# Spreading a rounded feed-forward over more steps of the attention that hides it

**Profiler page.** The page is one execution under the profiler, slowest core; times in us unless marked ns, Lnnn a source line. Parts: engine busy times, 40 slices in busy tenths (PEclk is TensorE's granted clock), DMA queues, the critical chain, the costliest instruction groups (busy, mean ns, idle before and its releaser), DMA issues. The chain is left out here.

```text
span 2265.3 us, 42128 instructions
## 1 busy us (share of the span) xinstructions
PE 1955.6 (86%) x15723; PEld 1379.9 (61%) x15723; DVE 1636.8 (72%) x3055; ACT 1242.1 (55%) x2103; POOL 969.3 (43%) x961
## 2 busy tenths in 40 slices
PE   3489999999999996699999999999999986957668
PEld 2346565565655664487777777777887863534446
DVE  3387787777787764588899999898888875533354
ACT  0256565565655652386676777676777752212222
POOL 0166656657566661285667776633333200000000
PEclk7699999999999997798899999899999987987879
DMA  1300000000000003744444444444544500015500
GB/s 49 78 27 14 14 14 27 13 15 14 14 27 1 1 1 101 81 122 107 118 116 109 111 109 100 94 111 106 127 109 111 142 2 1 0 48 129 133 0 7
DMA packets 83075, 141.66 MB, mean 63 GB/s; under 512 B 25680, under 2 KB 63656, under 8 KB 78156
## 3 DMA queue, kind: packets, MB, share of 16 engines
q1 hardware_dynamic: 78566, 120.18, 22.2%
q10 hardware_dynamic: 4326, 19.02, 3.0%
HBM read 111.43 MB, written 27.75 MB: 61 GB/s over the span
## 5 line engine op out<-in xcount | busy, mean ns | idle before, releaser
L1048 DVE CUSTOM_DVE_ANT_0 attn_prob<-attn_score,heads_bias 100x1444 f32<-100x1444 f32 x256 | 424.2, 1657 | 104.3 <-PE attn_score L843 102.1
L971 ACT ACTIVATE attn_prob<-attn_prob,attn_nmax 100x1444 f32<-100x1444 f32 x256 | 383.8, 1499 | 146.7 <-DVE attn_nmax L1048 139.7
L1363 POOL TENSOR_TENSOR attn_acc<-attn_acc,attn_z 121x400 f32<-121x400 f32 (+2 forms) x352 | 366.1, 1040 | 71.2 <-ACT attn_z L1526 24.0
L853 PEld LDWEIGHTS attn_ring<-k_ident,attn_prob 100*121 100x121 f32 (+1 forms) x3072 | 377.5, 192 | 27.4 <-issue 6.5
L1519 ACT ACTIVATE attn_z<-attn_score,attn_bias 121x400 f32<-121x400 f32 (+2 forms) x416 | 246.2, 592 | 255.8 <-PE attn_score L1400 252.8
L853 PE MATMUL attn_ring<-k_ident,attn_prob 100*121 100x100 f32 (+1 forms) x3072 | 376.3, 274 | 0.1
L1400 PE MATMUL attn_score<-attn_Q,attn_kT 128*121 128x400 f32 (+2 forms) x832 | 355.0, 510 | 19.4 <-DVE attn_rm L1584 16.1
L1411 PE MATMUL attn_av<-attn_z,attn_V 121*128 121x400 f32 (+2 forms) x832 | 357.9, 515 | 0.0
L1588 DVE SCALAR_TENSOR_TENSOR attn_rm<-attn_score,attn_bias,attn_rm 121x400 f32<-121x400 f32 (+2 forms) x384 | 242.6, 632 | 149.3 <-ACT attn_z L1519 145.0
L784 POOL TENSOR_TENSOR attn_pT<-attn_pT,heads_GT 121x400 f32<-121x400 f32 x216 | 221.1, 1040 | 149.0 <-ACT attn_pT L964 148.7
L964 ACT COPY attn_pT<-attn_ring 121x400 f32<-121x400 f32 x408 | 198.1, 489 | 99.6 <-PE attn_ring L853 91.7
(11 more groups left out here) (422 smaller groups left out, 2790.9 us busy)
## 6 DMA issues: line engine op xcount, KB each, us to landing
heads_stack<-keyparts SPq DMA_DIRECT2D x192, 270.8 KB
keyparts<-heads_kparts SPq DMA_DIRECT2D x16, 1083.0 KB, 5.4
heads_keys<-ctxT ACTq DMA_DIRECT2D x14, 722.0 KB, 6.3
attn_kT<-ctxT SPq DMA_DIRECT2D x10, 722.0 KB, 9.5
attn_V<-in_ctx SPq DMA_DIRECT2D x10, 665.5 KB
ctxT<-attn_ctxT SPq DMA_DIRECT2D x8, 722.0 KB, 3.3
attn_ctx<-in_ctx SPq DMA_DIRECT2D x8, 665.5 KB
heads_Q<-queries SPq DMA_DIRECT2D x16, 225.0 KB
```

The lines of the kernel that those rows point to most:

```text
L853: i_ = nc.tensor.transpose(ps[0:kc, x * T:(x + 1) * T], prob[:, s % NP, c0:c0 + kc], ident[0:T, 0:T])
L971: nc.scalar.activation(p, p, ACT.Exp, bias=nmax[:, n % 2, h_:h_ + 1], scale=-1.0, accum_out=den[:, n % 2, h_:h_ + 1]).then_inc(prob_ready, 1)
L1048: v.tensor_tensor_reduce(prob[:, s % NP, :], s_ps[0:T, 0:S2], bias[n % 2][:], 1.0, FLT_MAX, ALU.add, ALU.min, nmax[:, n % 2, h_:h_ + 1]).t ...
L1363: nc.gpsimd.tensor_tensor(a[0:kc, :], a[0:kc, :], zz[0:kc, c, :], ALU.add).then_inc(summed, 1)
```

**Timings so far.**

| | us |
|---|---|
| median of 3 runs (2258.64 to 2268.04) | 2261.88 |
| profiled execution, its own time | 2267.29 |
| its span | 2265.3 |
| TensorE matmul busy in the span | 1955.6 |
| VectorE busy | 1636.8 |
| ScalarE busy | 1242.1 |
| GpSimd busy | 969.3 |
| 1200 to 1300 us: TensorE / VectorE busy | 90.60 / 92.53 |
| the same: ScalarE / GpSimd busy | 69.44 / 69.10 |

**Task.**

```python
# attention of layer 1, per batch
attn = jax.nn.softmax(logits, axis=-1)
attn = attn * group_prob[:, None, :, :]
out = jnp.einsum('bhqk,bhkd->bhqd', attn, v)
...
# feed-forward of layer 1: D = 128, I = 352
def fp4_quant_dequant(x):
    xb = x.reshape(shape[:-1] + (shape[-1] // BLOCK, BLOCK))
    scale = jnp.max(jnp.abs(xb), axis=-1, keepdims=True) / 6.0
    scale = jnp.maximum(scale, jnp.float32(1e-12))
    xn = xb / scale
    idx = jnp.searchsorted(_MID, jnp.abs(xn))
    q = _GRID[idx] * jnp.sign(xn) * scale
    return q.reshape(shape)
gate = fp4_linear(x, w_gate)
y = fp4_linear(x, w_up)
h = jax.nn.silu(gate) * y
return fp4_linear(h, w_down)
```

**Patch.** Where a turn falls to "ava" in place of "vav", VectorE empties one bank and ScalarE two, with a GpSimd multiplication for each of ScalarE's; steps 2 and 4 of a block join 0, 8 and 10 in this. The nine roundings of the tokens go from 3+3+3 operations at offsets 10 to 12 to 2+3+2+2 at 10 to 13. Those of the products go from 3+2+2+2 at 16 to 19 to 2+2+2+2+1 at 18 to 22. The stages after move back by two or three steps.

```diff
         def shares(s):
-            if s < B * H and s % H in (0, 8, 10):
+            if s < B * H and s % H in (0, 2, 4, 8, 10):
...
         for u in range(B):
-            for what, offset in (("T", 13), ("A", 14), ("U", 15), ("H", 20), ("F", 21), ("S", 29), ("Q", 35)):
+            for what, offset in (("T", 15), ("A", 16), ("U", 17), ("H", 23), ("F", 24), ("S", 32), ("Q", 37)):
...
-                        if tail(s, 24) is not None:
-                            rstd(tail(s, 24), 1)
+                        if tail(s, 27) is not None:
+                            rstd(tail(s, 27), 1)
...
                             apply(tail(s, 10), 0)
-                            round_tokens(tail(s, 10), (0, 1, 2))
-                        if tail(s, 11) is not None:
-                            round_tokens(tail(s, 11), (3, 4, 5))
-                        if tail(s, 12) is not None:
-                            round_tokens(tail(s, 12), (6, 7, 8))
-                        for offset, ops in ((16, (0, 1, 2)), (17, (3, 4)), (18, (5, 6)), (19, (7, 8))):
+                        for offset, ops in ((10, (0, 1)), (11, (2, 3, 4)), (12, (5, 6)), (13, (7, 8))):
+                            if tail(s, offset) is not None:
+                                round_tokens(tail(s, offset), ops)
+                        for offset, ops in ((18, (0, 1)), (19, (2, 3)), (20, (4, 5)), (21, (6, 7)), (22, (8,))):
                             if tail(s, offset) is not None:
                                 round_products(tail(s, offset), ops)
-                        if tail(s, 22) is not None:
-                            moments(tail(s, 22), 1)
-                        if tail(s, 26) is not None:
-                            apply(tail(s, 26), 1)
-                        if tail(s, 36) is not None:
-                            next_parts(tail(s, 36), (0, 1))
-                        if tail(s, 37) is not None:
-                            next_parts(tail(s, 37), (2, 3))
+                        if tail(s, 25) is not None:
+                            moments(tail(s, 25), 1)
+                        if tail(s, 29) is not None:
+                            apply(tail(s, 29), 1)
+                        if tail(s, 38) is not None:
+                            next_parts(tail(s, 38), (0, 1))
+                        if tail(s, 39) is not None:
+                            next_parts(tail(s, 39), (2, 3))
```

**Outcome.** The kernel now needs 0.62% more time.

The changed kernel takes 2274.3 us (median of 16 runs, 2268.21 to 2283.29) against 2262.14 us for the kernel before (16 runs, 2253.87 to 2268.61). The ratio is 1.0062, with a 95% interval of 1.0044 to 1.008 (the two medians divided give 1.0054): slower by about 0.6%. The forecast was 2245 us, between 2224 and 2268.

A forecast was written before the change was run, and what follows sets the result against it. With one score buffer, each step costs about the longer of TensorE's and VectorE's work. Gains of 5.5 and 1.1 us (6.6) less 4.2 give 2.4 us a block, times seven 17 us: 2245 us, range 2224 to 2268.

The forecast's parts named there:

- the last one of the sum: First joined attention half: net gain of 2.4 us a block, times seven blocks with the wait, 17 us.
- can still meet GpSimd in step 13: Step 13 of a block: the last two token operations on VectorE can still overlap GpSimd work, some 0.5 us.
- TensorE's wait on the rounded tokens goes: Token transpose, moved to step 15: TensorE's 2.8 us wait and about 3 us clock loss go, counted as 5.5 us a block.
- The clock loss: TensorE's matmuls after the token wait run at half clock, about 3 us over all of them; said to go.
- Two turns, the emptyings of a PSUM bank, leave VectorE for ScalarE: Each block: two turns of 0.56 us each leave VectorE, a gain of 1.1 us.
- Given back by crowding: Up-projections in steps 0 and 1, product rounding in steps 5 to 7, token operations in step 13: 4.2 us a block.
- The strongest way to the other side: TensorE starves in steps 5 to 7, GpSimd's multiplications delay VectorE: 2265 or 2279 us; chance of slower 0.17.

**Why the prediction was wrong.**

A block here is 16 steps, one for each head of a batch; blocks 0 to 7 are layer 1's attention and blocks 8 to 15 layer 2's. The "bias of block 9" is built in block 8, one block ahead.

**The main cause.** The kernel is slower because the later offsets put VectorE's small token operations on top of GpSimd's building of the layer 2 bias, two operations of 7 us in one stretch, in block 8 and more than before in block 7. In block 7 the token operations moved, a step later and onto it. In block 8 the bias moved too: the change puts the reciprocal root of the second statistics, which stands ahead of the bias in GpSimd's program, three steps later. VectorE's operations then end only when GpSimd's do (2.90 us on 8 elements, 0.17 us when they don't meet), TensorE stands up to 5.10 us and then runs at half clock (granted clock 0.50, twelve transposes in 2.60 us in place of 1.41). With block 9's bias put ahead of that root in the changed kernel, and nothing else touched, the kernel took 2259.06 us in place of 2274.3, and block 8 59.3 us in place of 72.6. With the bias of block 8, which is built in block 7, moved off the token operations too it took 2247.16 us, and block 7 60.4 us in place of 70.7. The kernel before, made to build block 9's bias later, took 2275.79 us.

**The step that failed** is the last one of the sum, a gain of 2.4 us a block "times seven blocks", together with the term for token operations that "can still meet GpSimd in step 13, some 0.5 us". I read one block, 1200 to 1261 us, and took it for all. In blocks 3 to 6, where GpSimd's bias is one operation of 1.4 us, step 13 grows by 0.7 us, near that size. In block 8, step 10 alone takes 7.8 us with the meeting and 3.4 us with the bias moved, and with the half clock that follows the block costs 13.3 us more. Block 7 loses 9.4 us against the kernel before and block 8 13.7. The profile before held the warning: GpSimd's operations L455 and L457, 3.9 and 3.3 us, appear only from block 7 on, and GpSimd's program order ties them to the roots whose offset the diff changes. I followed VectorE's and TensorE's orders through the change, but not GpSimd's. The 2.4 us themselves were not there either, as the terms below show.

**TensorE's wait on the rounded tokens goes (forecast: 2.8 us a block, and about 3 us of clock).** The wait went: the token transpose doesn't wait for VectorE at all, and steps 12 and 14 of block 4 fell from 6.8 and 5.2 us to 3.3 and 2.7. The clock loss did not go at the ends of blocks 2, 3, 4 and 6. TensorE's timeline at the end of block 4 after:

```profile
1231.14 0.82 PE L843 MATMUL attn_score<-heads_stack,heads_Q 72*100 72x512 bf16 x3 [1.28 <-DVE attn_nmax L1048]
...
1236.19 2.60 PE L853 MATMUL attn_ring<-k_ident,attn_prob 100*121 100x100 f32 x12
```

With a wait of only 1.28 us ahead, twelve transposes take 2.60 us again. It costs more here than before, since step 0 now holds a key projection, an up-projection and the transpose for the next query at that clock: the step that follows block 4 takes 7.2 us, and 4.7 us where the clock was full.

**Two turns, the emptyings of a PSUM bank, leave VectorE for ScalarE (forecast: 1.1 us a block).** With only this part of the change in the kernel before, blocks 4 to 7 kept their 61.4 us and the kernel took 2260.54 us, ratio 0.9995 (0.9979 to 1.001). This term was 1.1 us a block, 7.7 us in seven, and nothing of it could be measured. What took it back was not followed; GpSimd's two added multiplications a block are in the same run.

**Given back by crowding (forecast: 4.2 us a block).** Where the clock stays full, a block costs 60.4 us against 61.4 before, so the net is 1.0 us a block and not 2.4. In block 5 of the changed kernel with only block 9's bias moved, where the clock was full, the steps that grew add up to 7.2 us and those that shrank to 8.2 us. From block 4 before to block 4 after the change, step 4 grows by 0.8 us, step 5 by 0.5, step 6 by 1.4 and step 8 by 1.5, while step 7 shrinks by 0.8. The direction was right, the size too small. With the clock loss the net is a loss of 0.7 to 2.5 us in blocks 3 to 6.

**What was not foreseen on the other side.** Block 1 gains 10.2 us. It has tokens but no products to round, so it had the wait and little to crowd: its steps 12, 14 and 15 fell from 6.8, 6.1 and 6.1 us to 3.2, 2.7 and 2.8. Block 2 gains 5.4 us; the kernel before with only the two turns moved took 61.1 us there as well, so this gain can't be put down to one part of the change.

**The strongest way to the other side** was named as starved TensorE in steps 5 to 7 and GpSimd's two more multiplications, with 2265 to 2279 us. The time of 2274.3 us lies in it, but by luck: the multiplications with the turns changed nothing measurable, and with the crowded steps left in the kernel gains 0.7% once the two meetings are gone. That this kernel's 2247.16 us is near the 2245 us of the forecast is luck as well, since in its profiled execution the gain comes from blocks 1 and 2 (15.5 us) and blocks 3 to 5 are slower than before.

**What to carry to other kernels.**

When work is shifted in a software pipeline, list for every engine what stands behind the shifted instruction in its program order, also on engines far off the critical path: here a root of 0.6 us held back a 7 us pair, and that order cost 15 us (2274.3 against 2259.06 us). Check the first and the last blocks by themselves, and those where the work changes kind, before multiplying a gain by the number of blocks. Keep small VectorE operations between SBUF operands away from long GpSimd stretches, and look for them in the trace by their outsized time (2.90 us on 8 elements), which counts as busy and not as waiting.

**What the runs showed of the hardware.**

- VectorE's blocked operation can stay blocked over several GpSimd instructions in a row. Before the change, one on 128 elements took 3.35 us and ended at 1235.42, right after GpSimd's bias and two multiplications (1231.86 to 1235.27). Where GpSimd paused for about 0.1 us between the two operations of the layer 2 bias, VectorE got in between. It can also get in where no pause shows: in block 7 after, an operation of 1.00 us ended at 1421.85, and GpSimd's three multiplications ran from 1420.62 to 1423.73.
- The end doesn't always fall together: in block 7 after, an operation with two SBUF inputs took 3.29 us and ended at 1416.74, about 0.6 us before GpSimd's scaling of the padding mask (1417.32).
- After a wait of 5.10 us TensorE stayed at half clock while it was busy without a pause, 24.70 of 24.70 us from 1483.30 to 1508.00 at a granted clock of 0.50 (1.2 GHz). Its transposes still took 2.60 us at 1504.33, and 1.41 us at 1510.78; a key projection and an up-projection lay between.
- The same code lost the clock in some blocks and executions and not in others. With only block 9's bias moved, blocks 5 and 6 ran at a granted clock of 1.00 in 60.4 us, block 3 at 0.93 in 64.2 us. Up to block 8 that program is the changed kernel's, whose profiled execution took 62.7 and 62.2 us in blocks 5 and 6. With the offsets changed alone, block 0, where that program is the one of before, took 55.2 us at a granted clock of 0.76, against 49.6 us and 0.90 before; that execution was the slowest of its ten (2284.39 us, median 2275.64). So part of the spread between runs can be of this kind. How much of the changed kernel's spread, 2268 to 2283 us, it explains was not tested.
